# Experts' rows scattered by indirect stores from the tile loop and read back by plain loads

**Trace summary.** The page is one execution under the profiler, slowest core; times in us unless marked ns, Lnnn a source line. Parts: engine busy times, 40 slices in busy tenths (PEclk is TensorE's granted clock), DMA queues, the critical chain, the costliest instruction groups (busy, mean ns, idle before and its releaser), DMA issues. The chain is left out here.

```text
span 1283.5 us, 17798 instructions
## 1 busy us (share of the span) xinstructions
PE 1078.4 (84%) x6284; PEld 775.7 (60%) x6285; DVE 628.0 (49%) x1364; ACT 378.2 (29%) x801; POOL 301.2 (23%) x354
## 2 busy tenths in 40 slices
PE   3798998946999999993179899768987967799998
PEld 2355655536999999992135555455765745465565
DVE  4775757443222222223887744365565638534422
ACT  2545545311222222220033313453433223211110
POOL 3113133321111111102544300233664500000000
PEclk9898989957999999997579999778788888899999
DMA  6000000044555545443111000300000011000000
GB/s 218 1 1 17 1 17 10 8 180 156 194 174 181 186 168 200 163 163 127 49 50 35 14 1 1 142 1 2 2 1 2 2 66 66 1 1 16 16 17 17
DMA packets 30600, 85.53 MB, mean 67 GB/s; under 512 B 5329, under 2 KB 18642, under 8 KB 23762
## 3 DMA queue, kind: packets, MB, share of 16 engines
q1 hardware_dynamic: 27090, 75.37, 16.7%
q0 software_dynamic: 3456, 9.44, 2.1%
HBM read 75.49 MB, written 9.31 MB: 66 GB/s over the span
## 5 line engine op out<-in xcount | busy, mean ns | idle before, releaser
L1015 PEld LDWEIGHTS e_bank_u<-e_x_feat,e_w 128*128 128x128 f32 x1248 | 146.8, 193 | 4.3 <-issue 1.3
L1015 PE MATMUL e_bank_u<-e_x_feat,e_w 128*128 128x128 f32 x1248 | 147.3, 277 | 1.8 <-ACT e_x_feat L1039 1.8
L1026 PE MATMUL e_bank_o<-moe_w,e_h_feat 128*128 x624 | 141.2, 379 | 0.6 <-DVE e_y_tok L1118 0.6
L1026 PEld LDWEIGHTS e_bank_o<-moe_w,e_h_feat 128*128 128x128 f32 x624 | 115.5, 190 | 15.1 <-issue 1.0
L1110 DVE SCALAR_TENSOR_TENSOR e_h_feat<-e_tanh,e_bank_u 128x512 f32<-128x512 f32 x78 | 53.6, 687 | 127.9 <-ACT e_tanh L1047 127.9
L1047 ACT ACTIVATE e_tanh<-e_bank_u 128x512 f32<-128x512 f32 x78 | 46.6, 597 | 213.0 <-PE e_bank_u L1015 213.0
L977 POOL DMA_INDIRECT e_x_tok<-xm_rows,e_slot_token x40 | 38.1, 951 | 241.2 <-PE e_bank_x L1004 233.6
L1661 POOL TENSOR_TENSOR g_qbd<-g_q_feat,g_head 128x1024 f32<-128x1024 f32 x32 | 64.8, 2034 | 46.3 <-PE g_bank_s L1784 26.0
L311 PE MATMUL bank_a<-h_feat,win 128*128 128x512 f32 x144 | 69.9, 628 | 5.6 <-DVE gate L658 5.6
L1118 DVE COPY e_y_tok<-e_bank_o 128x256 f32<-128x256 f32 x39 | 16.6, 425 | 95.5 <-PE e_bank_o L1026 95.5
L2386 PE MATMUL f_bank_g<-f_n_feat,moe_w 128*128 128x512 f32 x128 | 62.0, 608 | 1.2 <-ACT f_n_feat L2406 1.2
(11 more groups left out here) (409 smaller groups left out, 1912.1 us busy)
## 6 DMA issues: line engine op xcount, KB each, us to landing
e_w<-in_moe_w SPq DMA_DIRECT2D x39, 1024.0 KB, 4.9
moe_w<-in_moe_w SPq DMA_DIRECT2D x8, 1024.0 KB, 9.1
slot_out<-e_y_tok SPq DMA_DIRECT2D x39, 128.0 KB, 1.9
moe_w<-in_ffn_w SPq DMA_DIRECT2D x3, 1024.0 KB, 9.2
xm_rows<-xm_tok SPq DMA_DIRECT2D x4, 512.0 KB, 3.0
k_v_feat<-in_ctx_feat SPq DMA_DIRECT2D x4, 512.0 KB, 4.3
s_w<-in_switch_w SPq DMA_DIRECT2D x2, 1024.0 KB
c_c_tok<-in_ctx SPq DMA_DIRECT2D x4, 512.0 KB, 4.1
```

The lines of the kernel that those rows point to most:

```text
L1015: last = nc.tensor.matmul(bank_u[b][n][:, f, :], w1[b][:, k, P * (HALF * n + f):P * (HALF * n + f + 1)], x_feat[:, b, k, :], start=(k == 0 ...
L1026: last = nc.tensor.matmul(bank_o[1 - b][:], h_feat[:, 1 - b, f, :], w2[:, bass.ds(e, 1), f, :].rearrange("p a d -> p (a d)"), start=(f == ...
```

**Starting point.**

| what | us |
|---|---|
| median of 3 runs (lowest, highest) | 1284.14 (1283.02, 1289.72) |
| the profiled execution, its own time | 1285.25 |
| its span in the trace | 1283.5 |
| TensorE busy, experts' loop from 330 to 500 us | 170.00 of 170.00, granted clock 1.00 |
| TensorE busy, 592 to 613 us (start of the mixing stage) | 0 |
| wait of GpSimd for TensorE before its 32 fetches of x in 330 to 560 us, total | 201.6 |
| store of one tile, issue to landing, median (min, max) | 2.0 (1.7, 6.9) |
| indirect gather of one block of `k_back`, issue to landing, median (min, max) | 3.1 (2.7, 6.9) |

**Computes.**

```python
# block 1: mamba2, then a mixture of 8 experts, top 2 of each token
vals, idx = top_k(logits, 2);  wts = softmax(vals)
out[token] = sum(wts[c] * (silu(x @ w1[e_c]) @ w2[e_c]) for c in (0, 1))
# block 2: wkv mixing over time (time_decay, time_first), k = layernorm(x), v = ctx_2048
# block 3: a switch layer of 8 slots per expert, computed with one weight matrix for all tokens
# blocks 4 to 6: gated linear attention, channel attention, gated FFN with a Hadamard transform
```

**Patch.** The routing chain now also makes `slot_dest`, the row of its own (sequence, choice) block to which each slot of a tile belongs; slots with no token get rows of a region that nothing reads. GpSimd stores each tile with an indirect DMA (a scatter) to `expert_rows`, between its fetches of x, and the mixing stage reads the rows of a group with four plain loads of SyncE, in two halves with a semaphore each. The experts' block ends without GpSimd's drain. The mixing constants `keep` and `fac` are made inside the experts' block: a clear of `keep` ahead of the routing chain, the rest behind it. `ek` and `ekv` are cleared in their first columns alone. The diff, cut to its core:

```diff
-        block = ctx.enter_context(nc.Block())
+        block = ctx.enter_context(nc.Block(no_gpsimd_drain=True))
...
-            def store(t, b):
-                sp.wait_ge(y_ready, t + 2)
-                sp.dma_start(g.slot_out[bass.ds(t * P, P), :], y_tok[:, b, :]).then_inc(stored[b], 16)
+            sp.dma_start(time_decay[:], g.dram["time_decay"]).then_inc(time_loaded, 16)
+            sp.dma_start(time_first[:], g.dram["time_first"]).then_inc(time_loaded, 16)
...
+            def store(t):
+                pool.wait_ge(y_ready, t + 2)
+                p.indirect_dma_start(g.expert_rows, bass.IndirectOffsetOnAxis(ap=slot_dest[:, t:t + 1], axis=0),
+                                     y_tok[:, t % 2, :], None).then_inc(stored[t % 2], 16)
+            for t in range(4):
+                fetch(t)
+            pool.wait_ge(dest_ready, 1)
+            for t in range(TILES):
+                if t + 4 <= TILES:
+                    fetch(t + 4)
+                store(t)
...
+            act.wait_ge(time_loaded, 32)
+            nc.scalar.activation(fac[:, 1, :], time_decay[:], ACT.Exp).then_inc(mix_const, 1)
...
+            v.memset(keep[:], 0.0).then_inc(keep_clear, 1)
             route_dve(nc, dve, g, r, link, False)
...
-            link(v.tensor_copy(g.dest_at[:], dest[:]))
             dve.wait_ge(tokens_ps, 1)
-            link(v.tensor_copy(slot_block[:], bank_o[0][:, 0:TILES]))
-            link(v.scalar_tensor_tensor(out=slot_token[:], in0=slot_block[:], scalar=float(P),
-                                        in1=bank_o[0][:, TILES:2 * TILES], op0=ALU.mult, op1=ALU.add))
+            block_of, row_of = bank_o[0][:, 0:TILES], bank_o[0][:, TILES:2 * TILES]
+            link(v.tensor_scalar(slot_block[:], block_of, SEQS + 0.5, -float(SEQS), ALU.is_ge, ALU.mult))
+            link(v.scalar_tensor_tensor(out=slot_block[:], in0=block_of, scalar=-1.0, in1=slot_block[:],
+                                        op0=ALU.add, op1=ALU.add))
+            link(v.tensor_scalar(slot_block[:], slot_block[:], 0.0, float(P), ALU.max, ALU.mult))
+            link(v.tensor_tensor(slot_token[:], slot_block[:], row_of, ALU.add))
             dve.sem_inc(slots_ready, 1)
+            (eight linked operations on 128 x 39 that make slot_dest)
+            dve.sem_inc(dest_ready, 1)
...
             dve.sem_inc(table_ready, 1)
+            dve.wait_ge(keep_clear, 1)
+            for k in range(KD):
+                v.tensor_scalar(keep[:, k, :, 1:], keep[:, k, :, 1:], fac[:, 0, k:k + 1], None, ALU.add)
...
+            def load_rows(i):
+                for h in range(2):
+                    for c in range(2):
+                        sp.dma_start(back[:, c, 2 * h:2 * h + 2, :], rows[:, c, bass.ds(i * GROUP + 2 * h, 2), :])\
+                            .then_inc(gathered[h], 16)
+            load_rows(0)
...
             with sp.Fori(1, GROUPS) as i:
+                sp.wait_ge(moe_added, i * (2 * GROUP))
+                load_rows(i)
                 sp.wait_ge(v_used, i)
                 load_v(i)
...
-            def gather(i):
...
-                        p.indirect_dma_start(back[:, c, j, :], None, g.slot_out,
-                                             bass.IndirectOffsetOnAxis(ap=g.dest_at[:, n:n + 1], axis=0)).then_inc(gathered, 16)
-            gather(0)
...
-            v.memset(keep[:], 0.0).then_inc(consts, 1)
-            v.memset(ek[:], 0.0).then_inc(consts, 1)
-            v.memset(ekv[:], 0.0).then_inc(consts, 1)
...
+            v.memset(ek[:, :, :, 0:1], 0.0).then_inc(consts, 1)
+            v.memset(ekv[:, :, :, 0:1], 0.0).then_inc(consts, 1)
...
-                dve.wait_ge(gathered, i * (16 * 2 * GROUP) + 16 * 2 * GROUP)
...
+                        if c == 0 and j % 2 == 0:
+                            dve.wait_ge(gathered[j // 2], i * 32 + 32)
```

More of the change, by code:

```diff
@@ L898, in moe_phase @@
         assert BLOCKS <= P
-        slot_block, slot_token = sb("slot_block", P, TILES), sb("slot_token", P, TILES, dt=U32)
+        slot_block, slot_token, slot_dest = sb("slot_block", P, TILES), sb("slot_token", P, TILES, dt=U32), sb("slot_dest", P, TILES, dt=U32)
+        own, empty = sb("own", P, TILES), sb("empty", P, TILES)
         bank_x = ps("bank_x", P, KD, P)
@@ L907, in moe_phase @@
         tile_is_ready, same_ready, slots_ready = sem("tile_is_ready"), sem("same_ready"), sem("slots_ready")
-        experts_ready = sem("experts_ready")
+        experts_ready, dest_ready = sem("experts_ready"), sem("dest_ready")
+        time_decay, time_first = sb("time_decay", P, KD), sb("time_first", P, KD)
+        fac, keep = g.mix_fac, g.mix_keep
+        time_loaded, mix_const, keep_clear = sem("time_loaded"), sem("mix_const"), sem("keep_clear")
         rows_ps, here_ready, tokens_ps = sem("rows_ps"), sem("here_ready"), sem("tokens_ps")
@@ L952, in _ @@
                     load(m * 2 + (b + 3), 1 - b)
[L953 to L956, removed]
             for b in range(2):
-                sp.wait_ge(stored[b], 16 * ((TILES + 1 - b) // 2) + 16)
+                sp.wait_ge(stored[b], 16 * ((TILES + 1 - b) // 2))
         @block.gpsimd
@@ L966, in _ @@
             for n in range(BLOCKS):
-                p.memset(seq_block[:, n:n + 1], float(n % SEQS)).then_inc(iota_ready, 1)
+                p.memset(seq_block[:, n:n + 1], float(n + 1)).then_inc(iota_ready, 1)
             pool.wait_ge(tile_is_ready, 1)
@@ L972, in _, with fetch @@
             pool.wait_ge(slots_ready, 1)
-            for t in range(TILES + 1):
+            def fetch(t):
                 if t >= 2:
@@ L1034, in _ @@
             route_exps(nc, act, g, r, False)
+            act.wait_ge(time_loaded, 32)
+            nc.scalar.activation(fac[:, 1, :], time_decay[:], ACT.Exp).then_inc(mix_const, 1)
+            act.wait_ge(mix_const, 1)
+            nc.scalar.activation(fac[:, 0, :], fac[:, 1, :], ACT.Exp, scale=-1.0).then_inc(mix_const, 1)
+            act.wait_ge(mix_const, 4)
+            nc.scalar.activation(fac[:, 3, :], fac[:, 3, :], ACT.Exp).then_inc(mix_const, 1)
             def x_evac(t, b):
@@ new lines, in _ @@
+            link(v.tensor_copy(slot_block[:], block_of))
+            link(v.tensor_scalar(own[:], tile_iota[:], float(P), row_number[:, 0:1], ALU.mult, ALU.add))
+            link(v.tensor_scalar(empty[:], slot_block[:], 0.5, None, ALU.is_lt))
+            link(v.tensor_scalar(own[:], own[:], -float((TILES - 1) * P), None, ALU.add))
+            link(v.tensor_scalar(slot_block[:], slot_block[:], float(P), float((TILES - 1) * P), ALU.mult, ALU.add))
+            link(v.tensor_tensor(own[:], own[:], empty[:], ALU.mult))
@@ L1100, in _ @@
+            link(v.tensor_tensor(slot_block[:], slot_block[:], row_of, ALU.add))
+            link(v.tensor_tensor(slot_dest[:], slot_block[:], own[:], ALU.add))
+            dve.sem_inc(dest_ready, 1)
             link(v.tensor_scalar(g.moe_prob[:], r.prob[:], 0.5, None, ALU.mult))
+            dve.wait_ge(mix_const, 2)
+            v.tensor_scalar(fac[:, 2, :], time_first[:], 0.0, None, ALU.min).then_inc(mix_const, 1)
+            v.tensor_scalar(fac[:, 3, :], time_first[:], 0.0, -1.0, ALU.max, ALU.mult).then_inc(mix_const, 1)
@@ L1101, in _, with step @@
             dve.sem_inc(table_ready, 1)
+            dve.wait_ge(keep_clear, 1)
+            for k in range(KD):
+                v.tensor_scalar(keep[:, k, :, 1:], keep[:, k, :, 1:], fac[:, 0, k:k + 1], None, ALU.add)
             dve.sem_inc(y_ready, 1)
-            for b in range(2):
-                dve.sem_inc(stored[b], 16)
-            def step(s, b, first, last_step):
+            def step(s, b, first, last_step, s_min):
                 if not last_step:
@@ L1115, in step @@
                     dve.wait_ge(o_ps, s)
-                    dve.wait_ge(stored[1 - b], ((s - 1) // 2 * 16 + 16) if last_step else (s - 1 - (1 - b)) * 8 + 16)
+                    if s_min > 2:
+                        dve.wait_ge(stored[1 - b], ((s - 1) // 2 * 16) if last_step else (s - 1 - (1 - b)) * 8)
                     v.tensor_copy(y_tok[:, 1 - b, :], bank_o[1 - b][:]).then_inc(y_ready, 1)
-            steps(dve, step)
+            for s in range(3):
+                step(s, s % 2, s == 0, False, s)
+            with dve.Fori(1, PAIRS) as m:
+                for b in range(2):
+                    step(m * 2 + (b + 1), (b + 1) % 2, False, False, b + 3)
+            step(TILES, TILES % 2, False, True, TILES)
 def wkv_switch_phase(nc, g):
@@ L1139, in wkv_switch_phase @@
         v_feat = sb("k_v_feat", P, KD, GROUP, P)
-        time_decay, time_first = sb("k_time_decay", P, KD), sb("k_time_first", P, KD)
-        fac = sb("k_fac", P, 4, KD)
-        keep = sb("k_keep", P, KD, GROUP, SP1)
+        fac, keep = g.mix_fac, g.mix_keep
         ek, ekv = sb("k_ek", P, KD, GROUP, SP1), sb("k_ekv", P, KD, GROUP, SP1)
@@ L1165, in wkv_switch_phase @@
         r.loaded, r.loads = sem("s_loaded"), 16 * 5
```

(26 more changed lines are left out.)

**Outcome.** Run time stayed within half a per cent, down by 0.48%.

The changed kernel takes 1278.9 us (median of 20 runs, 1274.79 to 1285.94) against 1284.51 us before on the same chip: ratio 0.9952, 95% interval 0.9937 to 0.9967. That is 5.6 us between the medians, and 4.2 to 8.1 us by the interval. The profiled execution took 1279.17 us; its span is 1277.1 us.

The account below looks back on a forecast made before the run. TensorE's idle waits were taken as the bound: for eight gathers at the mixing stage's start and for the first gather at the experts' start. Sum: 1284.1 - 9.2 + 1.1 = 1276.0 us, range 1272.5 to 1280.5.

Parts of the forecast that it names:

- The first add comes 3.5 us behind the stage's start: Mixing stage's start: four plain loads of 256 KB by SyncE put the first weighted add about 3.5 us behind it.
- The stage starts 1 us later, because the last store is a scatter: End of the experts' loop: the last store, now indirect, moves the mixing stage's start from 591.8 to 592.8 us.
- The missing drain counts as nothing, as GpSimd had been idle for 25 us: End of the experts' block: leaving out GpSimd's drain was counted as no gain.
- The gain of the first add is the gain: Mixing stage: the first add heads the chain to the layer norm, so its 9.2 us carry to the end.
- The clear of keep and one more linked operation cost 1.1 us: Experts' start, ahead of and in the routing chain: the clear costs 0.92 us, four linked operations for three 0.2.
- The gather behind it was taken as unchanged: End of the routing chain: the gather that TensorE waits for 6.84 us got no added cost of its own.
- The loop hides the scatter; later groups gain nothing: Experts' loop and later mixing groups: GpSimd waits over 5 us of each 7.2 us step; zero counted for both.
- faster by over 0.5%: Whole kernel: the outcome given a chance of 0.80, against 0.15 for within 0.5% and 0.05 for slower.

**Why the prediction held within its range and was wrong in three steps.**

The main cause of the outcome: the first group's rows reach VectorE much sooner. Before, GpSimd issued eight gathers, one every 1.25 us, and the first weighted add came 17.5 us behind the last copy of the experts' loop; now four plain loads bring the rows and it comes after 8.2 us. With the gathers and the plain store put back, and the early constants and the missing drain kept, that stretch was 17.3 us again and the kernel took 1284.7 us against 1285.6 before. The prediction's reason, that TensorE stands idle there and nothing later gives the gain back, held.

The prediction's terms against the traces:

- *The first add comes 3.5 us behind the stage's start.* Measured 3.63 us. (Its parts, two issues of 0.4, 1.3 of transfer and 2 of latency, come to 4.1 us if none overlap; it wrote 3.5 without saying which do.)
- *The stage starts 1 us later, because the last store is a scatter.* Measured 4.61 us behind the last copy against 3.52, so 1.1 us. The scatter landed 2.4 us after its issue, not the 3.1 assumed, but the last plain store had taken 1.7 and not 2.0, and the scatter is issued 0.25 us later behind the copy.
- *The missing drain counts as nothing, as GpSimd had been idle for 25 us.* Wrong. That was true of the kernel before and not of the changed one, where GpSimd does the last store itself. With the drain put back alone the stage started 9.42 us behind the last copy, 4.8 us later, and the kernel took 1287.4 us, level with before. It is not only a store that makes the drain long: one indirect fetch added at the loop's end of the kernel before, and waited for, moved the start from 3.52 to 8.22 us, of which by an estimate 3.3 us are the drain (the start came 4.8 us behind the fetch's landing, against 1.5 us behind the scatter's landing without a drain). The sum was not hurt, since the change leaves the drain out. But the scatter only pays because of that one line, and the prediction did not see it.
- *The gain of the first add is the gain.* Wrong by about 2 us. Only the first half of the rows is there at 3.63 us; the other half comes at 6.43 us and the adds end 9.02 us after the stage's start, not 3.5 + 3.4 = 6.9. Counted from the stage's start that is 8.3 us less than before (17.32), where the prediction counted 10.2. In the profiled execution 0.3 us more is lost because ScalarE waits for the last switch weights; in the three other kernels that load rows and weights in the same way TensorE released ScalarE and nothing was lost, so this is no steady cost. Issued with nothing behind them, the rows were complete at 5.75 us. The size was wrong because one row of the trace, the first add, was taken for the whole group of eight.
- *The clear of keep and one more linked operation cost 1.1 us.* Measured 24.47 against 23.19 us to the ready slot_token, 1.3 us.
- *The gather behind it was taken as unchanged.* Wrong. It took 6.51 us from fetch to turn where it had taken 5.12, another 1.4 us. All five kernels with the scatter show 6.3 to 7.1 us, all three without it 5.1 to 5.9, with one trace of each. It was not the w1 loads' head start (6.40 us with them behind the fetch) and not the making of slot_dest beside it (7.10 us with that moved away). The cause stays open.
- *The loop hides the scatter; later groups gain nothing.* Both held: from the first turn to the last copy 287.9 us before and 288.1 after, TensorE without a gap from 330 to 500 us; and in the later groups no add waited for its rows, before or after.

Sum of what the two traces show where the change acts: from the last copy to the first exponential 27.39 us before and 20.50 after, so -6.9; the front +1.3 and +1.4; the loop +0.1: -4.1 us. Forecast was -8.1. From the first exponential to the end both traces take 668.1 us, and the rest of their difference, 2.4 us, lies in the unchanged first stage, whose length scatters by more than that between traces of any kernel. The measured median moved by 5.6 us, with an interval of 4.2 to 8.1, so 1278.9 us lies inside the range of 1272.5 to 1280.5, in its slower half. That it does is in part luck: the traces show only half of the forecast gain at the places that it named. The three other kernels with the scatter and without the drain also gained more against the kernel before (6.6 to 7.5 us by their ratios) than their traces account for there (4.2 to 5.0 us). Each is inside its own interval, but where some 2 us more come from stays open. The forecast of faster by over 0.5% was on the edge: by the ratio it was 0.48%.

**What to carry to other kernels.**

Here the queue of indirect DMAs at the start of a stage was paced by the engine that issued them: look whether the producer can put the rows in place while that engine is idle, so that the consumer needs a few plain loads. Whoever gives the last work of a block to GpSimd as an indirect DMA must look at what ends the block: here the drain would have taken back 4.8 us. And when a group of operations waits for data in pieces, forecast the end of the last piece, not the start of the first.

**What the runs showed of the hardware.**

With GpSimd's drain at the end of a block the next stage started 6.3 us after the last scatter of GpSimd had landed, and 4.8 us after an indirect fetch of GpSimd had landed; without the drain it was 1.5 us after the scatter's landing. SyncE's wait behind PEq at the block's end was 5.1 and 4.9 us in the two kernels with a drain behind an indirect DMA, and 0.2 us without the drain or with GpSimd idle for over 20 us. A scatter of 128 rows of 1 KB landed 2.4 us after its issue at the median, where the plain store of the same rows took 2.0. From the first fetch of x to its turn it was 6.3 to 7.1 us in the kernels with the scatter, before any scatter had run, and 5.1 to 5.9 us in those without; two suspects were tried and cleared.
